# Graph attention windows: the first quarter summed ahead of the next window's scores

### What does this kernel compute?

```python
h = (x @ W).reshape(n, H, C)                       # H = 4 heads, C = 64
al_src = jnp.einsum('nhc,hc->nh', h, a_src)
al_dst = jnp.einsum('nhc,hc->nh', h, a_dst)
e = jax.nn.leaky_relu(al_src[src] + al_dst[dst], NEG_SLOPE)
emax = jax.ops.segment_max(e, dst, num_segments=n)
ee = jnp.exp(e - emax[dst])
denom = jax.ops.segment_sum(ee, dst, num_segments=n)
alpha = ee / (denom[dst] + 1e-16)
msg = h[src] * alpha[:, :, None]
out = jax.ops.segment_sum(msg, dst, num_segments=n)
out = out.reshape(n, H * C) + bias_gat
y = out + x @ W_res + b_res                        # then a layer norm
```

### What does the change do?

VectorE's weighing of quarter 0 of a window, and the one-hot `spread_dst` of the window after it, move from the head of a slot to the slot before, between its third and fourth quarter's additions. TensorE sums quarter 0 before the next window's turn, destination terms and ends. ScalarE computes a window's fade in the window's own slot, behind the copy of the next scores, and no longer at the end of the slot before.

```diff
@@ VectorE, slot
                 if more:
-                    spread_dst(n, k, n // 2 + 1)
                     scan(n, k)
-                weigh(w, rw, 0)
                 tick(w * TICKS)
                 if more:
                     chain(n, k)
@@
                 adds(2)
+                if more:
+                    weigh(n, r, 0)
+                    if n + 1 < NW:
+                        spread_dst(n + 1, 1 - k, (n + 1) // 2 + 1)
                 adds(3)
                 tick(w * TICKS + 2)
@@ VectorE, ahead of the loop
             dve.wait_ge(gates_in, 48)
+            weigh(0, 0, 0)
+            spread_dst(1, 1, 1)
             for w in range(NW):
                 slot(w, w < NW - 1)
@@ ScalarE, slot
                 if more:
                     scores(n, k, r, n // RING + 1)
+                fades(w, w % 2)
                 weigh(w, w % RING, 1)
@@
                     exps(n, k, r)
                     if n + 1 < NW:
                         pick_dst(n + 1, 1 - k)
-                    fades(n, k)
                 tick(w * TICKS + 2)
@@ ScalarE, ahead of the loop
             exps(0, 0, 0)
-            fades(0, 0)
@@ TensorE, slot
+                quarter(0)
                 if more:
                     turn(n, k)
                     dst_terms(n, k)
                     ends(n)
-                quarter(0)
                 tick(w * TICKS)
                 if more:
                     carries(n)
```

### Where does the old version spend its time?

One profiled execution on the slowest core, in us unless ns is written; L12 is line 12 of the kernel. 1 busy time (PEld: TensorE's weight loads), 2 busy tenths in 40 slices (PEclk: granted clock), 3 DMA queues, 4 the chain that ended last, 5 costly groups with the idle time before them and its releaser, 6 DMA issues. The chain is left out here.

```text
span 6403.2 us, 76708 instructions
## 1 busy us (share of the span) xinstructions
PE 3926.0 (61%) x19857; PEld 2943.4 (46%) x19857; DVE 3392.9 (53%) x9204; ACT 2401.1 (37%) x7580; POOL 3473.9 (54%) x3623
## 2 busy tenths in 40 slices
PE   5166677767767677672555555555555554555999
PEld 3145555555555555561333333343433333334566
DVE  5444444444444444453656655566656665557345
ACT  3222222222222222232445544454545454544221
POOL 3366666666666666645555555555555555552221
PEclk9578888888888888885666666666666666667999
DMA  3545555545554455523343333333434343333331
GB/s 106 182 137 143 140 141 142 140 139 141 141 143 139 136 141 141 143 83 104 110 114 109 109 110 110 109 112 109 116 109 116 106 113 110 108 105 113 86 94 40
DMA packets 338619, 766.70 MB, mean 120 GB/s; under 512 B 79926, under 2 KB 178328, under 8 KB 338046
## 3 DMA queue, kind: packets, MB, share of 16 engines
q0 software_dynamic: 202512, 593.49, 33.9%
q1 hardware_dynamic: 135662, 168.07, 8.2%
HBM read 712.42 MB, written 58.60 MB: 120 GB/s over the span
## 5 line engine op out<-in xcount | busy, mean ns | idle before, releaser
L1438 POOL DMA_INDIRECT gat_steps_rows<-table,edges x1708 | 1632.3, 956 | 1306.0 <-PE gat_steps_sum_ps L1875 599.3
L826 POOL DMA_INDIRECT flow_rows<-table,edges x1708 | 1625.7, 952 | 1047.2 <-issue 421.5
L1875 PE MATMUL gat_steps_sum_ps<-gat_steps_rows,gat_steps_onehot 128*128 128x264 f32 x3416 | 1124.7, 484 | 273.9 <-issue 189.7
L1173 PE MATMUL flow_sum_ps<-flow_rows,flow_onehot 128*128 128x256 bf16 x5124 | 837.8, 310 | 480.2 <-issue 230.7
L1875 PEld LDWEIGHTS gat_steps_sum_ps<-gat_steps_rows,gat_steps_onehot 128*128 128x128 f32 x3416 | 765.1, 236 | 487.2 <-issue 253.4
L899 DVE TENSOR_TENSOR acc<-flow_sum_ps,acc 128x256 f32 x854 | 360.4, 422 | 1129.9 <-PE flow_sum_ps L1173 557.3
L1173 PEld LDWEIGHTS flow_sum_ps<-flow_rows,flow_onehot 128*128 128x128 bf16 x5124 | 549.2, 112 | 687.8 <-issue 325.2
L1593 DVE TENSOR_TENSOR acc<-gat_steps_sum_ps,acc 128x264 f32 x854 | 369.2, 432 | 932.7 <-remote 633.5
L1741 ACT ACTIVATE gat_steps_rows<-gat_steps_rows 128x64 f32<-128x64 f32 x3408 | 826.7, 335 | 8.8 <-issue 8.8
L1821 PE MATMUL gat_steps_lanes_ps<-ident,gat_steps_score 128*64 128x128 f32 x214 | 73.6, 447 | 955.8 <-ACT gat_steps_score L1718 815.8
L1225 PE MATMUL flow_y_ps<-flow_w,flow_hid 128*128 128x256 f32 x1568 | 507.5, 455 | 189.4 <-issue 113.3
(11 more groups left out here) (382 smaller groups left out, 5844.7 us busy)
## 6 DMA issues: line engine op xcount, KB each, us to landing
gat_steps_drow<-drow SPq DMA_DIRECT2D x107, 512.0 KB
flow_rows<-table,edges POOLq DMA_INDIRECT x1708
gat_steps_rows<-table,edges POOLq DMA_INDIRECT x1708
expert_w<-in_L_ffn_w SPq DMA_DIRECT2D x16, 1024.0 KB
table<-start_parts SPq DMA_DIRECT2D x49, 192.0 KB, 1.8
gat_steps_mask<-masks SPq DMA_DIRECT2D x428, 12.1 KB
table<-flow_row SPq DMA_DIRECT2D x49, 130.0 KB
gat_steps_self_row<-table SPq DMA_DIRECT2D x49, 130.0 KB
```

The source lines that it names most:

```text
L826: nc.gpsimd.indirect_dma_start(out=rows[n % RING][:, t, :], out_offset=None, in_=g["table0"][:, :], in_offset=bass.IndirectOffsetOnAxis(ap ...
L1173: ins = t.matmul(sum_ps[i % 2][:, :], onehot[i // AHEAD % 2][:, i % AHEAD * T + u, :], rows[i % RING][:, u, part * D:(part + 1) * D], star ...
L1438: nc.gpsimd.indirect_dma_start(out=rows[w % RING][:, t, 0:RW], out_offset=None, in_=g["table1"][:, :], in_offset=bass.IndirectOffsetOnAxis ...
L1875: ins = t.matmul(sum_ps[(w * SPW + s) % BANKS][:, :], onehot[k][:, i, :], rows[r][:, i, :], start=(i == s * T), stop=(i == s * T + T - 1))
```

### What were the times without the change?

| what | value |
|---|---|
| time, median of 3 runs | 6396.08 us (6372.93 to 6407.56) |
| the profiled execution's own time | 6405.0 us, span 6403.2 us |
| PE, DVE, ACT, POOL busy over the span | 61%, 53%, 37%, 54% |
| 3500 to 5300 us, fade operations (one a window) | 67 |
| window's one-hot for the destination terms (L1497), mean | 2288 ns |
| weighing of one quarter on VectorE (L1578), mean | 1194 ns |
| scaling of a head's row on ScalarE (L1741), mean | 335 ns |

### Did it help?

Change in run time: -0.72%.

The kernel after the change takes 6351.08 us (median of 10 runs, 6324.43 to 6372.7) as against 6401.28 us before (10 runs beside them); the ratio is 0.9928, 95% interval 0.9906 to 0.9949. It is faster by 0.7%, some 50 us, where 385 us were forecast; a change within 2% counts as the same here.

A forecast was written before the change was run, and what follows sets the result against it. The prediction took the attention window, 27.2 us with 20.1 us of GpSimd gathers and two waits, as the bound; 3.6 us less times 107 windows takes 385 us off 6,396, giving 6,010 us, range 5,860 to 6,290.

The forecast's parts named there:

- The side: Whole kernel: the change makes it faster, chance 0.88, as against 0.06 for same and 0.06 for slower.
- 3.6 us a window: Attention stretch: each window shortens by 3.6 us to about 23.6 us; times 107 windows, 385 us off 6,396.
- The release: ScalarE's wait ahead of the fade: ends within 3 us of GpSimd running out of gathers it may issue, reason unknown.
- the 5.6 us wait: GpSimd before a window's first sum is posted: 5.6 us a window, 374.1 us over 67 windows, to go almost wholly.
- gives part of it back: Scan path: the scores' turn stands behind the first quarter's 3.5 us, so scans, segments and edges get hardly shorter.
- 3.5 us of VectorE work: VectorE: one-hot (2.3 us) and weighing (1.2 us) move from behind the release into its idle time.
- A hold of fixed length: Rival, attention stretch: the hold has a fixed length, so only about 1 us per window is won, 6,290 us.
- The one on the slow side: Rival: gathers hold posts mid-window, scan path starts 3.5 us later, windows grow about 1 us, 6,500 us; slower 0.06.

### Why was the prediction wrong?

The forecast was 6,010 us, 5,860 to 6,290; it came to 6,351, ratio 0.9928. The side was right, the size was not: 3.6 us a window were forecast and 0.56 us came. A change of under 2% either way had been given a chance of 0.06.

**What bounds the stretch.** It was read that GpSimd is idle 7 us of a 27.2 us window, because it waits for TensorE's posts: 5.6 us for the first sum of a window and 2.0 us for the last ones. TensorE's posts come late while GpSimd issues gathers; that lateness is the hold. With gathers for four windows only, the kernel before took 5643 us instead of some 6,400, a window 20.07 us instead of 27.23, and no post came over 1 us late. With gathers the fade's post had been late by 7.17 us in the mean.

**The release.** It was assumed that the end of the hold, the release, is tied to GpSimd running out of gathers it may issue. That fits both kernels: it came a median of 2.4 us after the end of the last gather before the change and 2.5 us after it.

**The step that failed: quarter 0 stands right behind the release, its first sum is posted some 2 us after it, and so the 5.6 us wait goes.** The hold isn't bound to the fade. In the kernel after, TensorE comes to quarter 0 and to the next window's turn while the gathers still run, and both are held. The posts of quarter 0's first and second sum were 7.8 and 5.4 us late in the windows in which GpSimd waited for them (33 and 39 of 68), the turn of the next scores 4.9 us, the destination terms 7.6 us, and ScalarE no longer stood idle ahead of the fade. The release then lets GpSimd issue only the gathers that hang on quarter 0. The next ones need quarter 1, and ahead of that stand the scans, ends, chain and carries: 7.1 us from the release to that gather in the window looked at, as against 8.5 us before. So GpSimd's wait of 5.6 us a window, which was to vanish, measured 5.0 us. It had moved from quarter 0's first sum to quarter 1's. That is the main cause of the small gain: the hold, and GpSimd's two waits with it, moved by one quarter and hardly shrank.

**Part of the change works against the rest.** With TensorE's order alone put back (the turn ahead of quarter 0) the kernel took 6269.76 us, ratio 0.9763 (0.9726 to 0.9801), as against 0.9928 with the whole change. There the turn's post is on time (median 0.01 us) and the fade's is 5.2 us late, with the scores no longer behind the fade. Without gathers the same two orders stand the other way round, 5796 us with the turn first and 5711 us with quarter 0 first (one run each). So quarter 0 ahead of the turn costs only while gathers run. That the turn's late post is what costs is argued from the lateness; no run holds the turn alone. The forecast did say that the scan path starts later and gives part back, but charged that to quarter 0's own sums, not to the hold.

**VectorE's work out of the path.** It was forecast that 3.5 us of VectorE work (quarter 0's weighing and a one-hot) go into its idle time and no longer stand between the release and the scans. This is the part that pays: the kernel before with these moves alone took 6278.73 us, ratio 0.9804 (0.9782 to 0.9827), more than the whole change brought.

**The worth of the order.** The 3.6 us a window were forecast from the wait that would vanish. Without gathers the kernel before took 5643 us and the kernel after 5711 us, windows of 20.07 and 20.65 us. With every post on time the new order isn't shorter. By the code, turn, scans, chain, segments and edges follow one another in both; that this is the reason was not tested by itself.

**The rivals.** A hold of fixed length was put at 6,290 us, the nearest of the cases priced. That it lies near is luck: what the traces show is a release at the same distance from GpSimd's last gather in both kernels (2.4 and 2.5 us), as the forecast itself had it. The one on the slow side (posts held in mid-window and a later scan path, 6,500 us) named what happens to the turn, but charged it as a loss on top, where it took the place of the fade's.

**What stays open.** Without gathers there is no hold: shown. The 512 KB broadcast of a window's destinations doesn't make it: without it the turn was 4.84 us late, as with it. With 12 of 16 gathers a window the turn's post was on time and a window 21.4 us. By what path a gather delays another engine's post isn't settled, nor whether its issue or its transfer does it. The Trainium skill, page "DMA: Bandwidth & Descriptors", section "Why a DMA increments its semaphore by 16 and not by 1", says that each of up to 16 engines writes its own increment at the end of a transfer; the kernel's waits count 16 a gather, but no run here shows whether those writes crowd out TensorE's.

### What carries over to other kernels?

Where a wait ends on "remote", compare the semaphore's event with the recorded end of the operation that posts it; if it is late, the hold is a thing of its own, and moving the waiting operation may only choose what gets held, as here. Put behind such a hold the posts on which the least hangs, and off the longest path: the fade, not the turn of the scores. Try the parts of a reordering one by one, since a part that helps without the hold can cost with it (quarter 0 ahead of the turn: 0.9 us a window won without gathers, 0.5 us lost with them).

### What did the runs show of the hardware?

- TensorE's posts came 0.01 to 0.02 us after the recorded end when GpSimd issued no indirect gathers, and 5 to 8 us late in a part of each window when it issued 16 of them a window, 1.25 us apart. In such a hold (4012 to 4019 us of the kernel after) the granted clock was 0.50, 1.2 GHz, and the records show TensorE busy for 0.45 of 7 us.
- ScalarE is slowed too, in the last part of a hold: in the kernel after, scalings that need no semaphore start 0.70 us apart at 4017.50 to 4018.91 instead of 0.24 us, and normally again from the release on; 117.6 us of such gaps, "issue" ahead of L1745, lie between 3500 and 5300 us. The same kernel without gathers has 2.3 us of them in its whole span.
- In both kernels the release came a median of 2.4 to 2.5 us after the end of GpSimd's last gather.
- A quarter fewer gathers took 5.3 us off a window (5.0 us are their own issue time), and the turn's lateness from 4.93 to 0.02 us.
